# Row sums of a head group: one transpose and four shuffles in place of a wide broadcast and four transposes

## The diff under test

GpSimd widens each column to 8 instead of 32, in the order head, row tile, so that one 128x128 block holds the group. TensorE transposes that block once, and ScalarE copies its 128 columns to `r_rows`, in which row 32 j + 8 t + e holds the reciprocals of head j and row tile t. Four VectorE shuffles then copy, within each quarter of 32 partitions, partition 8 t to all 32, into the 128 columns of tile t in `recip`. A new semaphore `r_wide` joins them to `weigh` and to ScalarE's next copy.

```diff
-            recip_wide = sb(l1, "recip_wide", [P, NT * J, HD])
+            r_cols = sb(l1, "r_cols", [P, J, NT, SPARE])
+            r_rows = sb(l1, "r_rows", [P, P])
...
-                wide = [P, NT * J, HD]
-                nc.gpsimd.tensor_tensor(recip_wide[:, :, :],
-                                        inv_sum[:, :].rearrange("p (a o) -> p a o", o=1).broadcast_to(wide),
-                                        zeros_inv[:, :].rearrange("p (a o) -> p a o", o=1).broadcast_to(wide),
+                wide = [P, J, NT, SPARE]
+                nc.gpsimd.tensor_tensor(r_cols[:, :, :, :],
+                                        inv_sum[:, :].rearrange("p (t j o) -> p j t o", j=J, o=1).broadcast_to(wide),
+                                        zeros_inv[:, :].rearrange("p (t j o) -> p j t o", j=J, o=1).broadcast_to(wide),
                                         ALU.subtract).then_inc(wide_done, 1)
...
             def spread_recip(b, g):
 
                 pe.wait_ge(wide_done, G * b + g + 1)
-                for t in range(NT):
-                    ins = nc.tensor.transpose(t_bank[0][:, t * P:(t + 1) * P],
-                                              recip_wide[:, J * t:J * t + J, :].rearrange("p a d -> p (a d)"),
-                                              ident[:, :])
-                ins.then_inc(r_ps, 1)
+                nc.tensor.transpose(t_bank[0][:, 0:P], r_cols[:, :, :, :].rearrange("p j t e -> p (j t e)"),
+                                    ident[:, :]).then_inc(r_ps, 1)
...
             def copy_recip(b, g):
                 act.wait_ge(r_ps, G * b + g + 1)
-                need(act, oT_lo, G * b + g)
-                copy(recip[:, :], t_bank[0][:, :]).then_inc(r_sb, 1)
+                need(act, r_wide, G * b + g)
+                copy(r_rows[:, :], t_bank[0][:, 0:P]).then_inc(r_sb, 1)
...
+            def spread_rows(b, g):
+
+                dve.wait_ge(r_sb, G * b + g + 1)
+                need(dve, oT_lo, G * b + g)
+                for t in range(NT):
+                    ins = nc.vector.stream_shuffle(recip[:, t * P:(t + 1) * P], r_rows[:, :], [SPARE * t] * HD)
+                ins.then_inc(r_wide, 1)
+
             def weigh(b, g):
 
-                dve.wait_ge(r_sb, G * b + g + 1)
+                dve.wait_ge(r_wide, G * b + g + 1)
                 dve.wait_ge(pv_ps, 8 * b + 2 * g + 2)
                 tt(recip[:, :], pv_bank[:, :], recip[:, :], ALU.mult).then_inc(o_norm, 1)
...
                     if group_end:
+                        spread_rows(gb, gg)
                         weigh(gb, gg)
```

More of the change, by code:

```diff
@@ L33 @@
 STEPS = G * NT
+SPARE = HD // NT
 EPS = 1e-5
@@ L268, in gnn_program @@
         r_sb = sem("r_sb")
+        r_wide = sem("r_wide")
         o_norm = sem("o_norm")
@@ L1294, in _ @@
             copy_probT(B - 1, STEPS - 1, 3)
+            spread_rows(B - 1, G - 1)
             weigh(B - 1, G - 1)
```

## The computation

```python
a = jnp.einsum('bhnd,bhmd->bhnm', q, k) * scale + bias
row_nonzero = jnp.any(a != 0, axis=-1, keepdims=True)
a = jnp.where(row_nonzero, a, -jnp.inf)
p = jax.nn.softmax(a, axis=-1)
p = jnp.where(jnp.isnan(p), 0.0, p)
o = jnp.einsum('bhnm,bhmd->bhnd', p, v)
o = o.transpose(0, 2, 1, 3).reshape(B, N, D)
return o @ Wo.T
```

## Where the time went without the edit

| | |
|---|---|
| time, median of 3 runs | 2211.66 us (2209.36 to 2212.46) |
| profiled execution, span | 2207.8 us |
| TensorE busy | 2118.2 us (96%) |
| VectorE busy | 1585.9 us (72%) |
| ScalarE busy | 1565.0 us (71%) |
| GpSimd busy | 301.9 us (14%) |
| granted TensorE clock, 1200 to 2150 us | 1.00 |
| TensorE busy, 1200 to 2150 us | 939.57 of 950 us |
| chain of waits, by engine | TensorE 68%, issue 14%, ScalarE 8%, VectorE 7% |

### Its profile

The page is one execution under the profiler, slowest core; times in us unless marked ns, Lnnn a source line. Parts: engine busy times, 40 slices in busy tenths (PEclk is TensorE's granted clock), DMA queues, the critical chain, the costliest instruction groups (busy, mean ns, idle before and its releaser), DMA issues.

```text
span 2207.8 us, 42446 instructions
## 1 busy us (share of the span) xinstructions
PE 2118.2 (96%) x14627; PEld 1686.4 (76%) x14627; DVE 1585.9 (72%) x4020; ACT 1565.0 (71%) x3501; POOL 301.9 (14%) x659
## 2 busy tenths in 40 slices
PE   6999999689999999999999999999999999999996
PEld 5778887467777777777777777777777777777774
DVE  5887877366767676767676868686868686868675
ACT  3544443187878787878787878787878787878784
POOL 0000000110202020202020202020202020202011
PEclk9999999799999999999999999999999999999999
DMA  6444342687777777777777777777778777777761
GB/s 234 158 158 155 123 162 80 125 143 128 141 134 138 129 139 132 138 129 140 136 136 132 134 136 134 134 135 134 135 133 136 136 134 132 136 136 133 134 100 45
DMA packets 149008, 297.18 MB, mean 135 GB/s; under 512 B 14514, under 2 KB 14546, under 8 KB 148690
## 3 DMA queue, kind: packets, MB, share of 16 engines
q1 hardware_dynamic: 137490, 256.97, 62.1%
q0 software_dynamic: 11328, 37.76, 6.2%
HBM read 110.12 MB, written 50.33 MB: 73 GB/s over the span
## 4 chain that ended last, share of the span: by engine, by line
PE 68%; issue 14%; ACT 8%; DVE 7%; DMA 1%; POOL 0%; SPq 0%; DVEq 0%; ACTq 0%; POOLq 0%
PE bank L615 26%; PE bank L661 16%; PE bank L645 11%; PE bank L630 9%; ACT prob L886 4%; PE bank L535 2%; ACT probT L786 2%; DVE prob L1180 2%; PE bank L552 2%; DVE z L1145 1%; PE bank L653 1%; PE bank L587 1%; DVE st_ln L1138 1%; DMA qp<-stage_q 1%; ACT v L860 1%
## 5 line engine op out<-in xcount | busy, mean ns | idle before, releaser
L1180 DVE CUSTOM_DVE_ANT_0 prob<-bank,adj_sb 128x512 f32<-128x512 f32 x1024 | 657.8, 685 | 130.2 <-PE bank L630 128.4
L886 ACT ACTIVATE prob<-prob,neg_max 128x512 f32<-128x512 f32 x1024 | 731.6, 724 | 9.3 <-DVE neg_max L1189 5.4
L786 ACT ACTIVATE probT<-bank 128x512 f32<-128x512 f32 x824 | 455.3, 594 | 311.9 <-PE bank L661 309.5
L661 PE MATMUL bank<-ident,prob 128*128 128x128 f32 x4096 | 542.8, 275 | 9.8 <-ACT probT L786 9.7
L661 PEld LDWEIGHTS bank<-ident,prob 128*128 128x128 f32 x4096 | 465.5, 140 | 110.6 <-issue 45.3
L630 PE MATMUL bank<-kp,qp 128*128 128x512 f32 x1024 | 347.2, 420 | 9.0 <-DVE row_max L1180 8.0
L1194 DVE COPY probT<-bank 128x512 f32<-128x512 f32 x200 | 136.3, 685 | 231.7 <-PE bank L661 231.7
L645 PE MATMUL bank<-probT,v 128*32 128x256 f32 x4096 | 247.6, 382 | 7.6 <-DVE probT L1194 6.8
L630 PEld LDWEIGHTS bank<-kp,qp 128*128 128x128 f32 x1024 | 176.0, 190 | 41.3 <-DVE row_max L1180 18.7
L615 PE MATMUL bank<-xT,wkT 128*128 128x512 f32 x768 | 204.7, 403 | 1.5 <-DVE xT L959 1.5
L645 PEld LDWEIGHTS bank<-probT,v 128*32 128x32 f32 x4096 | 123.2, 109 | 108.0 <-issue 44.8
(11 more groups left out here) (112 smaller groups left out, 2088.1 us busy)
## 6 DMA issues: line engine op xcount, KB each, us to landing
kp<-stage_k SPq DMA_DIRECT2D x256, 256.0 KB, 6.7
qp<-stage_q SPq DMA_DIRECT2D x256, 256.0 KB, 8.4
x_raw<-in_x_dram SPq DMA_DIRECT2D x16, 1024.0 KB, 7.5
adj_raw<-in_adj_t_dram SPq DMA_DIRECT2D x16, 1024.0 KB, 9.6
outT_spill<-outT SPq DMA_DIRECT2D x16, 1024.0 KB, 5.1
v<-outT_spill SPq DMA_DIRECT2D x16, 1024.0 KB, 15.3
z<-in_x_dram POOLq DMA_DIRECT2D x64, 256.0 KB, 4.5
adj_sb<-in_adj_dram SPq DMA_DIRECT2D x64, 256.0 KB, 8.1
```

What stands on the lines that cost most here:

```text
L661: ins = nc.tensor.transpose(t_bank[j % 2][:, mt * P:(mt + 1) * P], prob[:, s % 2, j, mt * P:(mt + 1) * P], ident[:, :])
L786: return nc.scalar.activation(dst, src, ACT.Copy, scale=scale)
L886: nc.scalar.activation(prob[:, s % 2, j, :], prob[:, s % 2, j, :], ACT.Exp, scale=2.0, bias=neg_max[:, s % 2, j:j + 1], accum_out=row_sum[ ...
L1180: nc.vector.tensor_tensor_reduce(prob[:, s % 2, j, :], s_bank[j][:, :], adj_sb[:, t, :], 1.0, LOWEST, ALU.add, ALU.max, row_max[:, g % 2, ...
```

## A guess before measuring

It took TensorE to set the pace in the attention stage; 15 us saved less 3 us for delayed row maxima gave about 12 to 13 us, hence 2199 us, range 2185 to 2213.

## On the chip

The kernel needs nearly the same time, 0.16% more.

The changed kernel took 2214.51 us (median, 2211.86 to 2217.27) where the kernel before took 2211.45 us beside it: a ratio of 1.0016, with a 95% interval of 1.0010 to 1.0022. It is slower, by 3 us.

What follows compares the result with a forecast made beforehand.

Steps and rivals of the forecast that it cites:

- The saving on TensorE: Attention group ends, three of four a batch: dropping three transposes saves 0.31 to 0.33 us each, 15 us in all.
- No saving at step 8: Group end of step 8: TensorE sat idle 0.48 us for VectorE's probT copy; saved time only lengthens that.
- The price of the shuffles: VectorE, four 128x128 shuffles a group: estimated 0.25 to 0.3 us each, some 0.9 us a group with overlap.
- Hidden at steps 0, 4 and 12: VectorE: waits for weighted values, 26.7 us in all, hide most at steps 0 and 12; slack at step 4.
- The step that failed: VectorE at step 8, queue nearly full: shuffles may delay next row maxima 0.1 to 0.3 us, 2 to 5 us in all.
- The way to slower that it named: Shuffles about 2 us a group delay maxima, exponentials, transposes at steps 4 and 8: 32 us against 15, near 2228 us.

## Review

### Why the prediction was wrong

It forecast 2199 us, 12 to 13 us faster; measured were 2214.5 us, 3 us slower than the kernel before beside it. The main cause: at the group end of step 8, and there alone, the four shuffles delay the weighing on VectorE by 0.95 us; ScalarE waits for its result (2.03 us instead of 1.06 us) with the copy of it to oT, the attention's output, which stands ahead of the next step's exponentials in ScalarE's queue; so TensorE gets the probabilities late, and each batch loses 0.92 us of the 0.97 us that the other three group ends gain. The number that shows it: the shuffles alone, added to the kernel before ahead of the weighing, cost 16 us (2225.3 against 2209.2 us); the same shuffles directly behind the weighing brought it to 2211.6 us, 0.1% above the kernel before. That the result is 3 us slower, and not about even, comes from a smaller loss between the batches, whose cause is open (below).

- The saving on TensorE, 0.31 to 0.33 us at three group ends of four and 15 us in all: right. 0.33 us were read in the trace at step 4, and 0.97 us a batch make 15.5 us.
- No saving at step 8, where TensorE waits for VectorE's copy of probT anyway: right; its idle time there grew from 0.48 to 0.81 us.
- The price of the shuffles, "some 0.9 us a group": right, 297 ns each and 0.95 us until the weighing starts. The Trainium skill, page "VectorE: DVE Perf Modes", section "The TRN2 errata — SBUF-src ops pay a fixed extra latency per instruction", gives (N + 151) / 0.96 ns for a 32-bit addition of two tensors of N columns, which carried over to a shuffle of 128 columns is an estimate of 291 ns. The trace's 297 ns for a shuffle agree.
- Hidden at steps 0, 4 and 12: right; with the shuffles added to the kernel before, the steps that follow these group ends took what they had taken, to 0.01 us. At steps 0 and 12 the weighing had waited some 0.75 us for the weighted values, and at step 4 its result is copied only two steps later.
- The step that failed: "At step 8 its queue is nearly full, and the shuffles may delay the next row maxima by 0.1 to 0.3 us: 2 to 5 us in all." The place was right, and so was the delay of the row maxima: from one row maxima to the next, the step with the shuffles grew by 0.15 us (7.22 to 7.37 us). By itself that costs little: with ScalarE's copy moved out of the way it is still there, and this step and the next together are 0.07 us longer than before. What the prediction put at nothing is ScalarE's wait, with which the next step grew by 0.77 us as well (7.03 to 7.80 us). It looked at what stands behind the shuffles in VectorE's own queue and not at who reads the weighing's result: ScalarE, which already waited 1.06 us for it. Instead of 3 us, 16 x 0.92 = 15 us were lost there.
- The Trainium skill, page "PSUM — Partial Sum Buffer", section "Engine vs sequencer instructions", says that the queues of ScalarE, VectorE and GpSimd are strict FIFO. The trace agrees: in the changed kernel the exponential starts at 1380.87 us, right behind the copy to oT that had started at 1380.33 us, 3.35 us after the row maxima that it needs; with that copy moved away it starts 0.67 us after them.
- The way to slower that it named, shuffles at twice the estimate that cost a microsecond each at steps 4 and 8 of a batch, did not come about: they kept to the estimate, and 0.92 us at step 8 alone were enough.

That the path is ScalarE's queue and not the work on VectorE was shown from the other side too: with the copy to oT moved from step 8 to step 10, shuffles and weighing left where they are, the changed kernel took 2199.3 us, 0.42% less than the kernel before (0.28 to 0.56%), while the same move without the change gave a ratio of 1.0001 (0.9991 to 1.0010). With step 8 alone put back to the four transposes it took 2200.4 us, beside 2209.2 us.

What stays open: in each kernel with the single transpose, the last step of a batch and the first of the next are longer by 0.16 to 0.22 us together, some 3 us in all, also where the loss at step 8 was undone; in the kernels with shuffles but four transposes they are not. This is what turns 0.97 us gained against 0.92 us lost a batch into a slower kernel. In 4 to 6 of the 14 batches averaged in each of these profiles, TensorE is shown waiting 0.15 to 0.49 us before the first scores of the next batch, in the kernels with four transposes in none, and the trace names no releaser. These scores read what a transfer packs; that TensorE now arrives before the transfer is an argument and was not tested.

### What to carry to other kernels

When work is added to an engine that is not the bottleneck, look not only at its idle time but at who reads the result behind the new work, and where that reader stands in its own queue: an engine that already waits for this result ahead of work for the bottleneck may have no time left. Whether a wait is free is seen one step further, at the reader's next wait for the bottleneck: here 1.06 us of waiting and the 0.53 us of the reader's own copy used up what the reader would otherwise have idled a little later (1.60 us), and the next 0.95 us were paid almost in full. Before giving such a change up, move the reader's instruction behind the work that the bottleneck needs: it turned 0.16% slower into 0.4% faster.

### What the runs showed of the hardware

- Four 128x128 32-bit shuffles in a row start 0.20 to 0.22 us apart though each is recorded with 0.29 to 0.31 us. Each brings an instruction that loads its mask, of 14 ns in the median and recorded with the same start; what it costs by itself no run shows.
- The instruction behind the four shuffles starts 0.32 us after the start of the last one where it waits for it (the weighing of the changed kernel) and 0.20 us after it where it does not (the residual sum, with the shuffles behind the weighing).
- By the recorded starts, the scores follow a single 128x128 transpose after 0.02 us and four of them after 0.35 us. Dropping three of four saved 0.33 us, and not three times the 0.27 us that one is recorded with.
- GpSimd's broadcast to 128 columns took 429 ns in the median and that to 512 columns 1047 ns; ScalarE's copy of 128 columns took 271 ns and that of 512 columns 597 ns, in the median. At step 8 the time that ScalarE saved went into a longer wait for TensorE, 2.16 us instead of 1.84 us; elsewhere what the two are worth was not tested by itself.
